# Stationary expert weights, and token mixing inside the projections, in a two-layer model kernel

## The edit

The experts' `w1` and `w3` lie side by side in one tensor. GpSimd copies those of a tile's expert to a fixed place, one of two in turn (`w_now`). `up` multiplies with pieces of them as the stationary operand and the turned tile as the moving one, so the hidden values come out turned and `down` uses them directly, one tile behind `up`. In the recurrence a copy of the mixing weights is scaled by `keep_mu` once, and each of four projections becomes two products added up in the accumulator: one with the tokens, one with the shifted tokens.

```diff
-        w1, w3 = sb("w1", [P, NE, HID]), sb("w3", [P, NE, HID])
+        w13 = sb("w13", [P, NE, 2, HID])
...
+            def weights_of(i):
+                for m in range(2):
+                    n = 2 * i + m
+                    wait(pool, s_eup, n - 1)
+                    pool.nop().then_inc(s_apart_pool, 1)
+                    e = pool.value_load(owner[0:1, ds(n, 1)], min_val=0, max_val=NE - 1)
+                    pool.tensor_copy(w_now[:, m, :, :].rearrange("p a n -> p (a n)"),
+                                     w13[:, ds(e, 1), :, :].rearrange("p b a n -> p (b a n)")).then_inc(s_wnow, 1)
...
             def copy_turned(n, m):
                 act_e.wait_ge(s_tr, n + 3)
...
-                nc.scalar.activation(turned[:, m % 4, k0:k1, :].rearrange("p k n -> p (k n)"),
-                                     bank[:, 6 + m % 2, k0 * P:k1 * P], ACT.Copy).then_inc(s_trc, 1)
+                nc.scalar.activation(xT_tile[:, (m + 2) % 4, :], bank[:, 6 + m % 2, 0:P], ACT.Copy).then_inc(s_trc, 1)
...
             def up(n, m):
                 te.wait_ge(s_trc, n + 1)
-                te.nop().then_inc(s_apart_te, 1)
-                e = expert_of(n)
-                for a, w in enumerate((w1, w3)):
-                    last = mm(bank[:, 2 + 2 * (m % 2) + a, 0:HID], turned[:, (m - 2) % 4, HT, :],
-                              w[:, ds(e, 1), :].rearrange("p a n -> p (a n)"), start=True, stop=True)
+                wait(te, s_eact, n - 1)
+                te.wait_ge(s_wnow, n + 1)
+                for a in range(2):
+                    for k in range(HT):
+                        last = mm(bank[:, 2 + 2 * (m % 2) + a, k * P:(k + 1) * P],
+                                  w_now[:, m % 2, a, k * P:(k + 1) * P], xT_tile[:, m % 4, :],
+                                  start=True, stop=True)
                 last.then_inc(s_eup, 1)
...
             def down(n, m):
-                te.wait_ge(s_trc, n + 4)
+                te.wait_ge(s_eact, n + 1)
...
-                    last = mm(bank[:, (m % 8) // TQ, (m % TQ) * P:(m % TQ + 1) * P], turned[:, (m + 1) % 4, k, :],
+                    last = mm(bank[:, (m % 8) // TQ, (m % TQ) * P:(m % TQ + 1) * P],
+                              act[:, SHT + m % 2, k * P:(k + 1) * P],
                               w2[:, ds(e, 1), k, :].rearrange("p a n -> p (a n)"), start=(k == 0), stop=(k == HT - 1))
...
-            v.tensor_scalar(keep_mu[:, :], keep_mu[:, :], -1.0, 1.0, ALU.mult, ALU.add).then_inc(s_setup, 1)
+            ch.link(v.tensor_scalar(keep_mu[:, :], keep_mu[:, :], -1.0, 1.0, ALU.mult, ALU.add))
+            for m in range(4):
+                last = v.tensor_scalar(mix_w_star[:, m, :], mix_w[:, m, :], keep_mu[:, m:m + 1], None, ALU.mult)
+            last.then_inc(s_setup, 1)
...
-            def mix(*inputs):
-
-                def part_of(b, par):
-                    dve.wait_ge(s_star, b + 1)
-                    for m in inputs:
-                        v.scalar_tensor_tensor(mixed[:, m, :], x_star[:, :], keep_mu[:, m:m + 1], yT[:, :],
-                                               ALU.mult, ALU.add).then_inc(s_mix, 1)
-                return part_of
...
-            READY = {2: normalise, 5: mix(3, 1), 6: mix(0), 9: low_part(0, 6, 2), 10: mix(2),
-                     13: low_part(1, 0, 3), 15: bonus_of}
+            READY = {2: normalise, 9: low_part(0, 6, 2), 13: low_part(1, 0, 3), 15: bonus_of}
...
             def project(bk, m):
                 te_out = bank[:, bk, :]
-                return mm(te_out, mix_w[:, m, :], mixed[:, m, :] if m < 4 else yT[:, :],
-                          start=True, stop=True).then_inc(s_proj, 1)
+                last = mm(te_out, mix_w[:, m, :], yT[:, :], start=True, stop=m == 4)
+                if m < 4:
+                    last = mm(te_out, mix_w_star[:, m, :], x_star[:, :], start=False, stop=True)
+                return last.then_inc(s_proj, 1)
...
             def project_wk(b, par):
-                te.wait_ge(s_mix, 4 * b + 1)
+                te.wait_ge(s_star, b + 1)
                 project(5, 3)
-                te.wait_ge(s_mix, 4 * b + 2)
                 project(6, 1)
...
             def project_v(b, par):
-                te.wait_ge(s_mix, 4 * b + 4)
+                wait(te, s_hadd, b - 1)
                 project(0, 2)
```

More of the change, by code:

```diff
@@ L171, in lm_tower @@
         keep_mu = sb("keep_mu", [P, 4])
+        mix_w_star = sb("mix_w_star", [P, 4, D])
         pick = sb("pick", [P, DK, P], f32r)
@@ L199, in lm_tower @@
         x_rows = sb("x_rows", [P, 2, TQ, D])
-        turned = sb("turned", [P, 4, HT + 1, P])
+        xT_tile = sb("xT_tile", [P, 4, P])
+        w_now = sb("w_now", [P, 2, 2, HID])
         e_rows = sb("e_rows", [P, 2, TQ, D])
@@ L219, in lm_tower @@
         x_star = sb("x_star", [P, T])
-        mixed = sb("mixed", [P, 4, T])
         k1 = sb("k1", [P, 2, T])
@@ L283, in lm_tower @@
         s_out = sem("s_out")
-        s_phase = [sem(f"s_phase{n}") for n in range(6)]
+        s_phase = sem("s_phase")
         s_var, s_rstd, s_var2, s_rstd2 = sem("s_var"), sem("s_rstd"), sem("s_var2"), sem("s_rstd2")
@@ L307, in lm_tower @@
         s_eup, s_esilu, s_eact, s_tr, s_trc = sem("s_eup"), sem("s_esilu"), sem("s_eact"), sem("s_tr"), sem("s_trc")
-        s_edown, s_erows = sem("s_edown"), sem("s_erows")
+        s_edown, s_erows, s_wnow = sem("s_edown"), sem("s_erows"), sem("s_wnow")
         s_back = [sem(f"s_back{n}") for n in range(4)]
@@ L313, in lm_tower @@
         s_cy, s_cyt, s_cytc, s_star = sem("s_cy"), sem("s_cyt"), sem("s_cytc"), sem("s_star")
-        s_mix, s_proj, s_hi, s_lo = sem("s_mix"), sem("s_proj"), sem("s_hi"), sem("s_lo")
+        s_proj, s_hi, s_lo, s_hadd = sem("s_proj"), sem("s_hi"), sem("s_lo"), sem("s_hadd")
         s_mu, s_w, s_sig, s_vsum = sem("s_mu"), sem("s_w"), sem("s_sig"), sem("s_vsum")
@@ L349, in lm_tower @@
                   (tok_b[:, :], t["tok_b"].partition_broadcast(P)), (token_id[:, :], t["x"])]
-        WEIGHTS0 = [(gate_w[:, :], t["gate_w"]), (w1[:, :, :], t["w1"].rearrange("e d f -> d e f")),
-                    (w3[:, :, :], t["w3"].rearrange("e d f -> d e f")),
+        WEIGHTS0 = [(gate_w[:, :], t["gate_w"]), (w13[:, :, 0, :], t["w1"].rearrange("e d f -> d e f")),
+                    (w13[:, :, 1, :], t["w3"].rearrange("e d f -> d e f")),
                     (w2[:, :, :, :], t["w2"].rearrange("e (k p) d -> p e k d", p=P)),
@@ L360, in phase_end @@
         def phase_end(eng, n):
-            eng.nop().then_inc(s_phase[n], 1)
-            eng.wait_ge(s_phase[n], 4)
+            eng.nop().then_inc(s_phase, 1)
+            eng.wait_ge(s_phase, 4 * (n + 1))
         NQ = GH * TQ
@@ L385, in _ @@
                          zero_rows[:, None, :].broadcast_to([P, 8, XT * D // 8])).then_inc(s_cleared, 16)
-            sp.wait_ge(s_phase[0], 4)
+            sp.wait_ge(s_phase, 4)
             for dst, src in ROUTING:
@@ L415, in _ @@
                 sp.wait_ge(s_estore[par], 16 * (XG // 2 + par))
-            sp.wait_ge(s_phase[1], 4)
+            sp.wait_ge(s_phase, 8)
             sp.dma_start(*WEIGHTS1[0]).then_inc(s_weights1, 16)
-            sp.wait_ge(s_phase[2], 4)
+            sp.wait_ge(s_phase, 12)
             for dst, src in WEIGHTS2:
@@ L496, in _ @@
                         in_=y_all[:, j, :], in_offset=None, bounds_check=XT * P - 1).then_inc(s_dispatch, 16)
+            def weights_of(i):
[6 more added lines that the diff above has]
+                                     w13[:, ds(e, 1), :, :].rearrange("p b a n -> p (b a n)")).then_inc(s_wnow, 1)
+            pool.wait_ge(s_owner, 1)
+            turns(pool, XT // 2, weights_of)
             for par in range(2):
@@ L678, in tiles @@
                                          ACT.Silu).then_inc(s_esilu, 1)
-                    copy_turned(n, m)
+                    if not (isinstance(n, int) and n + 2 >= XT):
+                        copy_turned(n, m)
             def copy_turned(n, m):
                 act_e.wait_ge(s_tr, n + 3)
-                first = isinstance(n, int) and n < 1
-                last = isinstance(n, int) and n + 2 >= XT
-                k0, k1 = (HT if first else 0), (HT if last else HT + 1)
-                nc.scalar.activation(turned[:, m % 4, k0:k1, :].rearrange("p k n -> p (k n)"),
-                                     bank[:, 6 + m % 2, k0 * P:k1 * P], ACT.Copy).then_inc(s_trc, 1)
+                nc.scalar.activation(xT_tile[:, (m + 2) % 4, :], bank[:, 6 + m % 2, 0:P], ACT.Copy).then_inc(s_trc, 1)
             shared(0, B // 2)
@@ L693, in _ @@
             turns(act_e, XT // 8, tiles, last=True)
-            copy_turned(XT, XT)
             act_e.wait_ge(s_eact, XT)
@@ L1090, in tiles @@
                     dve.wait_ge(s_esilu, n + 1)
-                    dve.wait_ge(s_tr, n + 2)
+                    wait(dve, s_edown, n - 1)
                     v.tensor_tensor(act[:, SHT + m % 2, 0:HID], gated[:, m % 2, 0:HID],
@@ L1208, in add_output @@
```

(40 more changed lines are left out.)

## The computation

```python
# first layer, feed-forward
def _swiglu(x, w1, w3, w2):
    return jax.nn.silu(x @ w1.T) * (x @ w3.T) @ w2.T
scores = jax.nn.softmax(logits, axis=-1)
topk_w, topk_i = jax.lax.top_k(scores, TOP_K)
...
for i in range(e):
    ye = _swiglu(xf, w1[i], w3[i], w2[i]).astype(x.dtype)
    y = y + comb[:, i:i + 1].astype(x.dtype) * ye
...
# second layer, attention
def bqe(x, mu):
    cs = x.shape[-1] // 4
    x_star = jnp.concatenate([x[..., :cs], jnp.roll(x[..., cs:2 * cs], 1, axis=1), jnp.roll(x[..., 2 * cs:3 * cs], -1, axis=1), jnp.roll(x[..., 3 * cs:], 2, axis=1)], axis=-1)
    return x + (1.0 - jax.nn.sigmoid(mu)) * x_star
...
r = bqe(x, mu_r) @ Wr.T
k = bqe(x, mu_k) @ Wk.T
v = bqe(x, mu_v) @ Wv.T
g = jax.nn.sigmoid(x @ Wg.T)
c = bqe(x, mu_w) @ Ww.T
```

## Where the time went without the edit

| what | value |
|---|---|
| time, median of 3 runs | 1905.36 us (1904.41 to 1906.59) |
| the profiled execution: its time / its span | 1906.0 us / 1904.2 us |
| TensorE, VectorE busy | 1356.7 us (71%), 1109.9 us (58%) |
| ScalarE, GpSimd busy | 503.3 us (26%), 687.7 us (36%) |
| 640 to 835 us (experts): TensorE, VectorE, GpSimd busy | 184.69, 50.65, 0.00 us |
| 1000 to 1400 us (in the recurrence): the same, two stretches of 200 us | 131.62 and 136.30, 195.80 and 196.30, 120.64 and 115.70 us |
| granted TensorE clock in these three stretches, share of full speed | 0.99, 0.92, 0.87 |

### Profiler output for the unedited kernel

How to read it: one execution, slowest core, us unless ns; L and a number is a source line. 1 busy time by engine, 2 the same in 40 slices (tenths; PEclk the granted TensorE clock), 3 DMA queues, 4 the chain that set the end, 5 groups by cost and what they waited for, 6 DMA issues and landing times.

```text
span 1904.2 us, 20624 instructions
## 1 busy us (share of the span) xinstructions
PE 1356.7 (71%) x5650; PEld 807.7 (42%) x5651; DVE 1109.9 (58%) x2057; ACT 503.3 (26%) x767; POOL 687.7 (36%) x618
## 2 busy tenths in 40 slices
PE   2579888998669699996466666776666421688876
PEld 1235544554445466663233333343333211555654
DVE  3866666665442122233379999999999747700000
ACT  0034333334212233331143222232232100022221
POOL 6310000000127200027356655655556300067775
PEclk9588888888679899998789989978899755578897
DMA  1600000000001111111100000000000210023232
GB/s 47 227 1 1 0 0 0 0 0 0 12 18 52 46 52 47 44 42 50 47 0 1 1 0 1 0 0 0 0 0 0 86 36 0 3 47 60 47 61 26
DMA packets 58942, 50.32 MB, mean 26 GB/s; under 512 B 7479, under 2 KB 52314, under 8 KB 58636
## 3 DMA queue, kind: packets, MB, share of 16 engines
q1 hardware_dynamic: 42508, 32.40, 5.6%
q0 software_dynamic: 16384, 17.33, 4.6%
HBM read 29.12 MB, written 22.02 MB: 27 GB/s over the span
## 4 chain that ended last, share of the span: by engine, by line
PE 34%; DVE 32%; issue 17%; POOL 11%; DMA 3%; ACT 1%; DVEq 1%; POOLq 1%; SPq 0%; ACTq 0%
DVE bwd L1164 6%; PE bank L1633 6%; PE bank L1509 5%; DVE fwd L1162 4%; DVE term L1171 3%; PE bank L1547 3%; POOL back L505 3%; POOL out L584 3%; POOL x_slots L494 3%; PE bank L1660 3%; DVE neg_max L913 2%; PE bank L1903 2%; PE bank L1496 2%; PE bank L1534 2%; PE bank L1891 1%
## 5 line engine op out<-in xcount | busy, mean ns | idle before, releaser
L534 POOL TENSOR_TENSOR both<-fwd,bwd 128x512 f32<-128x512 f32 x128 | 139.5, 1090 | 153.8 <-DVE bwd L1164 153.7
L1730 PE MATMUL bank<-part,pick 128*128 128x512 f32 x256 | 100.6, 477 | 130.9 <-DVE term L1171 130.9
L523 POOL TENSOR_TENSOR kv<-k,v_all 128x512 f32<-128x512 f32 x128 | 167.4, 1308 | 72.4 <-ACT v_all L709 65.1
L913 DVE TENSOR_REDUCE neg_max<-bank 128x1 f32<-128x512 f32 x256 | 164.7, 685 | 28.1 <-PE bank L1509 27.9
L635 ACT ACTIVATE probs<-bank 128x1024 f32<-128x1024 f32 x128 | 129.6, 1024 | 147.5 <-PE bank L1534 145.8
L1162 DVE TENSOR_TENSOR_SCAN fwd<-bank,kv 128x512 f32<-128x512 f32 x128 | 155.3, 1213 | 5.2 <-POOL kv L523 3.0
L1164 DVE TENSOR_TENSOR_SCAN bwd<-bank,kv 128x512 f32<-128x512 f32 x128 | 152.8, 1193 | 0.0
L1738 PE MATMUL bank<-term,ident 128*128 128x512 f32 x256 | 150.4, 673 | 1.4 <-DVE term L1171 1.4
L505 POOL DMA_INDIRECT back<-e_slots,row_id x64 | 64.3, 1005 | 227.4 <-DMA e_slots<-e_rows 208.2
L1404 DVE TENSOR_SCALAR out_rows<-bank,list_w 128x128 f32<-128x128 f32 x64 | 18.0, 344 | 213.6 <-PE bank L1904 213.6
L483 POOL MEMSET all_ones<- 128x128 f32 x1 | 0.2, 204 | 392.9 <-DVEq L362 392.9
(11 more groups left out here) (295 smaller groups left out, 2612.1 us busy)
## 6 DMA issues: line engine op xcount, KB each, us to landing
x_slots<-act SPq DMA_DIRECT2D x1, 4608.0 KB, 16.1
x_rows<-x_slots SPq DMA_DIRECT2D x18, 256.0 KB, 2.9
e_slots<-e_rows SPq DMA_DIRECT2D x18, 256.0 KB, 2.4
f<-in_f SPq DMA_DIRECT2D x16, 256.0 KB, 3.0
w<-in_w SPq DMA_DIRECT2D x2, 1536.0 KB, 8.9
out<-h SPq DMA_DIRECT2D x1, 2048.0 KB, 8.8
y_rows<-picked SPq DMA_DIRECT2D x8, 256.0 KB, 2.3
sw<-in_sw SPq DMA_DIRECT2D x3, 384.0 KB, 6.3
```

The costliest lines, as they stand in the source:

```text
L523: pool.tensor_tensor(kv[:, e % 2, :], k1[:, par, :], v_all[:, e % 2, :], ALU.mult).then_inc(s_kv, 1)
L534: pool.tensor_tensor(both[:, e % 2, :], fwd[:, e % 2, 0:T], bwd[:, e % 2, 1:T + 1], ALU.add).then_inc(s_both, 1)
L913: v.tensor_reduce(neg_max[:, m // NQ, qt, h4:h4 + 1], bank[:, 2 + m % 2, :], AX, ALU.max, negate=True).then_inc(s_max, 1)
L1730: last = mm(bank[:, 3 + e % 2, :], pick[:, e, :], part1[:, par, lo, :], start=(lo == 0), stop=(lo == 1))
```

## Forecast, written ahead of the run

TensorE was taken to bound the expert stage and VectorE the recurrence: 4 us plus 41.8 us saved, less 11 us given back, about 35 us off 1905.4, so 1870 us, range 1846 to 1889 us.

## Timing with the edit

Run time went down by 3.6%.

The changed kernel takes 1833.99 us (median of 4 runs, 1831.57 to 1837.56) where the kernel before took 1905.97 us (1904.41 to 1906.82). The ratio is 0.964, with a 95% interval of 0.962 to 0.966, so about 72 us are gone, twice what was forecast.

The account below looks back on a forecast made before the run.

Parts of the forecast that it names:

- 35 us saved: Whole kernel: 4 us from the experts plus 41.8 from the recurrence, less 11, off 1905.4 us.
- forecast 4 us: Expert stage: a tile goes from 2.59 to an estimated 2.53 us, saving about 4 us over 72 tiles.
- so I count nothing more: Expert stage: the up product loses its register load, the down product keeps one; no further saving counted.
- TensorE being busy 185 of 195 us: Expert stage, 640 to 835 us: TensorE's busy share was taken to mean that it sets the end there.
- The twelve up passes: Expert stage: twelve passes of 128 columns at the down passes' 0.13 us each, about 1.6 us per tile.
- That tile's 2.59 us: Expert stage before: one tile's 1.35 us up products, 0.44 us four turns and 0.80 us down passes.
- forecast 30.8 us: Recurrence: 41.8 us of mixing leaves VectorE, less 10 us for lumps and 1 us for scaling the weights.
- the 10 us given back: Recurrence: added TensorE passes in three lumps per batch delay the broadcasts GpSimd's products feed on; 10 us off the saving.
- GpSimd as the way to the other side: Expert stage: copy, register load and waits might bring a tile to 3.6 us, kernel about 1938 us; slower given 0.07.
- the 1.96 us: Expert stage: estimate for GpSimd's copy of 768 elements per tile, at its product row's 1308 ns for 512.

## Review

### Why the prediction was wrong

The forecast was 1870 us, 1846 to 1889, from 35 us saved; 72 us were. The direction and the recurrence were about right, the expert stage was not. Of the 72 us, 32.7 came from the expert stage, most of them because a register load left TensorE's program there, and 37.4 from the recurrence, where VectorE no longer does the mixing.

**The experts were the main cause of the miss: forecast 4 us, measured 32.7** (from the last scatter of rows to the last down product, 205.0 to 172.3 us). The step that failed was the sentence that the up product loses its register load but the down product keeps one, "so I count nothing more". That put at nothing the load of an expert's number into a register that the change takes out of TensorE's up products. It rested on TensorE being busy 185 of 195 us, so that its passes would set the pace. In the kernel before they did not.

Three measurements show it. The pitch below is the mean distance from one tile's up product to the next. With the load put back ahead of the up products, where nothing uses it, the changed kernel's pitch rose from 2.30 to 2.68 us, 27 us between the first and the last up product. With the load taken out of the kernel before, and turns and wide passes left as they were, its pitch fell from 2.72 to 2.43 us and the stretch from 205.0 to 183.2 us. And with two loads per tile the turns are almost free: 2.72 us with them, 2.68 without, so tiles whose passes differ by three turns take nearly the same time.

The turns begin to count once one load is gone: put back into the changed kernel they raised the pitch from 2.30 to 2.475 us, 12.5 us over the stage. So the two savings do not simply add up. From the kernel before, removing the up load alone gives about 21 us and removing the turns alone about 3 (2.72 less 2.68 us, over 71 tiles); together they give the 30 us that were measured between the first and the last up product.

The engine's busy share hid this. With the up load taken out of the kernel before, the same passes were counted as 172.5 us busy instead of 183.6, and TensorE's idle time fell from 9.8 us to almost nothing: the end of a pass is modelled in the profile, and about half of the lost time had been counted as work.

**The twelve up passes were put too high.** They were sized at the down passes' 0.13 us each, 1.6 us; they took 1.34 us, and the four wide passes had taken 1.35. The 0.80 us of the down products from which the pace came held a wait ahead of the next up product. The same trace has a tile without it, whose down products start at 781.53 us and are followed by the up product at 782.20: 0.67 us, or 0.11 each. Its start, and the wait behind the tile that was used:

```profile
781.53 0.83 PE L1660 MATMUL bank<-w,turned 128*128 x6
...
784.78 0.94 PEld L1633 LDWEIGHTS bank<-w,turned 128*128 128x128 f32 x4 [0.16 <-issue]
```

That tile's 2.59 us were also not the mean of the stage, which was 2.72.

**The recurrence: forecast 30.8 us, measured 37.4** between the first and the last scan, with 1.0 us lost in front of it. That VectorE sets the time there and that its mixing would go was right. The term that was mis-sized is the 10 us given back because the added TensorE work comes in lumps: leaving the added products out altogether shortened the scans by 1.6 us only. The 39.0 us that the mixing took between the scans, less these 1.6, are the 37.4.

**GpSimd as the way to the other side did not come about.** Its copy of 768 elements took 827 ns, not the 1.96 us taken over from a product of two inputs. The register load and waits on GpSimd stayed inside the tile's 2.30 us, and inside 2.155 us where TensorE's program had no load left. In the changed kernel TensorE's up products waited 0.4 us in all, none of it named as GpSimd's.

### What to carry to other kernels

Where an engine is busy nearly all the time and yet shows waits called "issue", its program may be the limit and not its work: count the register loads per round, and test by fixing one address. Take the price of a round from the mean over the stage, and not from one round that looks typical. Where two limits lie close together their gains need not add up: price each with the other one present and absent. Before a copy or a lump of work is charged, look at whether the engine that takes it has idle time in every round; here 60 us of copies and 64 extra passes cost next to nothing.

### What the runs showed of the hardware

A register load on TensorE, with the signal ahead of it, cost 0.38 us per tile when it was added as the second of a tile (2.30 to 2.68 us), although nothing used the value. The last load of a tile, with the use of its number, cost 0.145 us (2.30 to 2.155 us with the down weights at a fixed address). These are what was left uncovered. The loads themselves stand in the trace, on TensorE's sequencer (`PEldq`); in the run with the up load put back (count: shortest, median and longest ns, then the first and last start):

```profile
L1629 PEldq TENSOR_LOAD <-owner x144: 295/302/698, 640.2 to 833.1; - x144
```

The Trainium skill gives a floor of about 600 ns for a `tensor_load` ("DMA: Bandwidth & Descriptors", Latency and other measured facts). The records here are half of that, 302 ns in the median, and the measurement decides. The signal ahead of a load has records of 51 ns, but no run took the load away and kept its signal.

The same small operation of VectorE can take very different times. `gn_off` on one column per partition took from 159 to 1191 ns in the kernel before. In its groups between 1264 and 1268 us and its timeline (columns as above):

```profile
L1199 DVE TENSOR_TENSOR gn_off<-gn_gain,gn_mean 128x1 f32<-128x1 f32 x1 | 1.2, 1157 | 0.0
```

```profile
1264.31 1.29 POOL L523 TENSOR_TENSOR kv<-k,v_all 128x512 f32<-128x512 f32 x1 [2.19 <-ACT v_all L709]
...
1264.45 1.16 DVE L1199 TENSOR_TENSOR gn_off<-gn_gain,gn_mean 128x1 f32<-128x1 f32 x1
```

It starts behind GpSimd's product and ends with it, at 1265.6 us. The Trainium skill ("SBUF — State Buffer", section "SBUF: two separate sides") says that VectorE operations with two inputs there and GpSimd operations that read it share one pair of ports, and that whichever starts first holds the pair for the whole instruction. The row agrees with that. It would explain why idle time and busy time of VectorE changed places when the added products were left out, but no run took the collision itself away, so this part stays open.
